# Row scatters and fetches of the first expert layer: which come in bursts of four and which in pairs, each with a wait for landing

## The chip, the cores and the metric

The kernel runs on one core of one Trainium2 chip. The metric is the device time of one execution in microseconds. The core has five engines with instruction streams of their own: PE multiplies matrices (its weight loads are listed as PEld), DVE and ACT work on vectors, POOL is a slower vector engine that here also issues every indirect DMA (rows gathered or scattered through a list of row numbers), and SP issues the plain DMAs. Engines wait for each other, and for DMAs, on semaphores; a DMA raises its semaphore by 16 when it has landed.

## The reference

Four blocks, each a gated cross attention followed by a gated feed-forward layer, on 16 sequences of 256 rows of width 128 (4096 rows, 32 tiles of 128 rows). The part that the change touches is the feed-forward layer of the first block, in which each row goes to two of eight experts:

```python
x = x + tanh(g_xattn[0]) * attention0(layernorm(x), ctx, ctx)
# feed-forward layer 0
logits = x_flat @ gate_w.T
top_w, sel = top_k(softmax(logits), 2)
combine = sum(one_hot(sel, 8) * (top_w / sum(top_w))[..., None], axis=1)
h = gelu(einsum('th,ehf->tef', x_flat, W1) + b1)        # 128 -> 512
y = einsum('tef,efh->teh', h, W2) + b2                  # 512 -> 128
out = einsum('teh,te->th', y, combine) + shared_expert(x_flat)
x = x + tanh(g_ffn[0]) * out
...
# blocks 1, 2, 3 in the same way, with other feed-forward layers
```

## The kernel before

The first expert layer does not compute all experts for all rows. It sorts the rows by expert in HBM: every row of the 4096 is written twice to `sorted_x` (once for each expert chosen), the experts run over 71 sorted tiles of 128 rows, in 18 groups of four tiles (the last has three), their outputs go to `sorted_y`, and each row fetches its two outputs back and adds them, weighted, to `x`. The rows come in two halves of 16 tiles; within each half they are sorted by themselves, and only the groups in between hold rows of both.

**Scatters** (`moe_gpsimd`, L1471 to L1477, on POOL). 64 indirect DMAs, two for each of the 32 tiles, each of which writes 128 rows of 512 bytes from `xrows` to `sorted_x`. `sent` counts from 0 to 31 in each half. Whenever `sent` is a positive multiple of `BURST` (4), POOL first waits until all scatters of this half that were sent have landed. At the start of the second half `sent` is 0 again, and there is no wait there. After the last scatter POOL waits for both halves and computes the attention masks of the later blocks (`penalties`, L1424 to L1431).

**Loads and stores of groups** (`moe_sync`, on SP). SP loads groups 0 to 5 of `sorted_x` after the first half's scatters have landed. Before the load of group 6 it waits for the second half's:

```python
for h, pairs in enumerate((range(1, ALONE // 2), range(ALONE // 2, n))):
    if h:
        sp_.wait_ge(s_sc[0][1], CHOICES[0] * HT * 16)      # L332, L333
    with sp_.Fori(pairs[0], pairs[-1] + 1) as i:
        for s in range(2):
            ...
            load(i * 2 + s, s)                             # L321
            store(i * 2 + s - 2, s)                        # L324, L325
```

**The experts.** For each sorted tile DVE copies the weights of its expert into a ring (L1343 to L1346), PE multiplies up into `psS` (L1221), ACT applies gelu (L1278), PE multiplies down into `psO` (L1231); PE also transposes each group that was loaded (L1213), and DVE adds the bias for each group (`outputs`, L1380), after which SP stores it.

**Fetches** (`fetch` and `fetch_half`, L1435 to L1456, on POOL). When ten groups are stored (`SHARED`), the first half's rows are fetched: chunks `c` = 0 to 3, each with eight indirect DMAs (`m` = 0 to 7) from `sorted_y` to `xrows`. POOL waits at `m` = 4 for the first four of the chunk, and at `m` = 0 of chunks 1 to 3 for the chunk before. The second half's fetches (`c` from 4 on) are issued later, a few in each step of the stream that follows, without such waits.

**Combining** (`combine`, L1314 to L1329, on DVE). In groups 13 to 16 DVE adds one chunk of the first half's fetched rows to `x` each (L1325), when all eight fetches of the chunk have landed, and takes their statistics (L420). This stands in DVE's order ahead of that group's weight copies and bias. After the fourth chunk POOL computes inverse deviations from the statistics (`deviations`, L863 to L875), with which ACT and PE begin the next block's attention while the last tiles of experts run.

Of the kernel before, what the change touches and what calls it, by code (L numbers as in the profile page):

```python
# [26 lines left out]
NC = NT // CH  # L27
# [9 lines left out]
HT = NT // 2  # L37
# [8 lines left out]
ROWS3 = GROUPS[1] // 2 * CT  # L46
ZW = D + 4
YS = 5
BURST = 4
E2, F2 = 4, 256  # L50
EPS = 1e-5
NEG = -float(2 ** 100)
# [22 lines left out]
class Stage:  # L75


    def __init__(self, std=None, xn=None, xt=None, xnT=None, xs=None, kept=None, xa=None, ctx=None, kraw=None, vraw=None, kv=None, qp=None, qT=None, kblk=None, vblk=None, scores=None, mx=None, sub=None,
# [20 lines left out]
                 t=2 * NT, pT=2 * NT, o=NT, attnT=NT, y=NT, x=NT)  # L99
# [3 lines left out]
def build(nc, ins, out, sorted_x, sorted_y, sorted_z):  # L103
    ctx = ExitStack()
    with ctx:
# [400 lines left out]
        def spread_chunk(pool, c):  # L506

            s = c % 2
            pool.wait_ge(s_stat, NT + CH * (c + 1))
            if c > 1:  # L510
                pool.wait_ge(s_nr, c - 1)
            rows_ = st[:].rearrange("p (c t) s -> p c t s", c=NC)[:, c:c + 1]
            deviations(pool, rows_, lna[:, s:s + 1], lnd[:, s:s + 1], lnr[:, s:s + 1], lnb[:, s:s + 1], lnh[:, s:s + 1], s_dev)
# [907 lines left out]
        def penalties(pool):  # L1421

            pool.wait_ge(ld["mask"], 5 * 16)
            nc.gpsimd.tensor_scalar(pen1, mk1, 0.0, NEG, ALU.is_equal, ALU.mult).then_inc(s_pen, 1)  # L1424
            nc.gpsimd.tensor_scalar(bias2[:], mk2[:], 0.0, NEG, ALU.is_equal, ALU.mult).then_inc(s_pen, 1)
            nc.gpsimd.tensor_scalar(pen3[:], mk3[:], NEG, None, ALU.mult).then_inc(s_pen, 1)
            nc.gpsimd.tensor_scalar(pkp, kp3[:], NEG, None, ALU.mult).then_inc(s_pen, 1)
            pool.wait_ge(s_pen, 4)
            for qt in range(QT):
                nc.gpsimd.tensor_tensor(bias1[:, :, qt, :], bias1[:, :, qt, :], pen1, ALU.add).then_inc(s_pen, 1)  # L1430
                nc.gpsimd.tensor_tensor(bias3[:, :, qt, :], pkp, pen3[:, qt, :].rearrange("p (a k) -> p a k", a=1).broadcast_to([P, B, SK]),  # L1431
                                        ALU.add).then_inc(s_pen, 1)
            pool.wait_ge(s_pen, 8)

        def fetch(pool, r, c, part):  # L1435

            nch = CHOICES[r]
            nt, s, k = CH * nch, c % 2, c // 2
            if k and part[0] == 0:
                pool.wait_ge(s_ga[r][s], k * nt * 16)  # L1440
            if r == 0 and c >= NC // 2 and part[0] == 0:
                pool.wait_ge(*FF[0].x(NC + c - NC // 2 + 1))
            at = c * nt % NT
            for m in part:
                if c < NC // 2 and m == BURST:
                    pool.wait_ge(s_ga[r][s], (k * nt + m) * 16)
                if c < NC // 2 and m == 0 and c:
                    pool.wait_ge(s_ga[r][1 - s], (c + 1) // 2 * nt * 16)
                nc.gpsimd.indirect_dma_start(fetched[:, at + m, :], None, sorted_y[0:SHARED * CT if c < NC // 2 else TOTAL[0] * P], bass.IndirectOffsetOnAxis(rows[:, c * nt + m:c * nt + m + 1], 0)).then_inc(s_ga[r][s], 16)  # L1449

        def fetch_half(pool, r, h, chunks):

            for s in range(2):
                pool.wait_ge(s_st[r][s], SHARED // 2 * 16)
            for cc in chunks:
                fetch(pool, r, h * (NC // 2) + cc, range(CH * CHOICES[r]))  # L1456

        def moe_gpsimd(pool, r):

            spread_chunk(pool, NC - 1)  # L1460
            pool.wait_ge(ld["ffn0"], (2 * (E0 + 1) + 1) * 16)
            nc.gpsimd.tensor_tensor(bs0[:], b2[:, E0, :], tg[:, LAYERS:LAYERS + 1].broadcast_to([P, D]), ALU.mult).then_inc(s_bs, 1)
            pool.wait_ge(s_bs, 1)
            for c in range(NC):
                pool.wait_ge(s_nr, c + 1)
                xc = x[:, c * CH:(c + 1) * CH, :]
                nc.gpsimd.tensor_tensor(xc, xc, bs0[:].rearrange("p (t d) -> p t d", t=1).broadcast_to([P, CH, D]), ALU.add).then_inc(s_bs, 1)
            pool.wait_ge(s_rt[r], ROWS_AT[r])
            pool.wait_ge(ld["zero"], ROWS // CT * 16)
            pool.wait_ge(ld["blank"], 3 * 16)  # L1470
            for t in range(NT):  # L1471
                for m in range(CHOICES[0]):
                    at = t * CHOICES[0] + m
                    sent = at % (CHOICES[0] * HT)
                    if sent and sent % BURST == 0:
                        pool.wait_ge(s_sc[0][t // HT], sent * 16)
                    nc.gpsimd.indirect_dma_start(sorted_x, bass.IndirectOffsetOnAxis(rows[:, at:at + 1], 0), xrows[:, t, :], None).then_inc(s_sc[0][t // HT], 16)  # L1477
            for h in range(2):
                pool.wait_ge(s_sc[0][h], CHOICES[0] * HT * 16)
            penalties(pool)  # L1480
            fetch_half(pool, r, 0, range(NC // 2))

        def scatter_rows(pool, h, tiles):
# [3 lines left out]
            for t in tiles:  # L1487
                k = h * HT + t
                if t and t % BURST == 0:
                    pool.wait_ge(s_sc[1][h], t * 16)  # L1490
# [717 lines left out]
        def stream_gpsimd(pool):  # L2208
# [23 lines left out]
            for n in range(FIRST, FINAL):  # L2232
                cq, cf = query_norm(n), ffn_norm(n)
                lastq, lastf = query_norm(n - 1), ffn_norm(n - 2)
                if cq is not None:
                    pool.wait_ge(*((s_bn1, CH * (cq + 1)) if cq < NC else (s_bnq, CH * (cq - NC + 1))))
                if cf is not None:
                    pool.wait_ge(s_bnf, CH * (cf + 1))
                if cq is not None and cq >= NC // 2 or cf is not None:
                    spread(n, ("query", cq) if cq is not None else ("ffn", cf))  # L2240
                if early_scatter_at(n) is not None:
                    scatter_rows(pool, 0, early_scatter_at(n))
                if 0 <= 2 * (n + AHEAD) - 2 < OWN_SHIFT and 2 * (n + AHEAD) - 2 not in own_units:
                    shift(2 * (n + AHEAD) - 2)
                if lastf is not None and NC <= lastf < 2 * NC:
                    add_row(("ffn", lastf), b2c[:], s_b2)
                if lastq is not None:
                    add_row(("query", lastq), bx[:, layer(2 * lastq) - 1, :], s_bx)
                if 0 <= 2 * (n + AHEAD) - 1 < OWN_SHIFT:
                    shift(2 * (n + AHEAD) - 1)  # L2250
                if n == 1 - AHEAD:
                    for s in range(2):
                        pool.wait_ge(s_st[0][s], GROUPS[0] // 2 * 16)
                for c, m in fetch_at(n):
                    fetch(pool, 0, c, range(m, m + 1))
                if scatter_at(n) is not None:
                    scatter_rows(pool, 0, scatter_at(n))
# [54 lines left out]
        @block.gpsimd  # L2312
        def _(pool):
            pool.wait_ge(ld["ctx"], 16)
            pool.wait_ge(ld["first"], 2 * 16)
            pool.wait_ge(ld["att0"], 6 * 16)
            pool.wait_ge(s_vz, 1)
            att_gpsimd(pool, 0)
            moe_gpsimd(pool, 0)
            stream_gpsimd(pool)  # L2320
            last_experts_gpsimd(pool)
# [66 lines left out]
```

## Time and profile before

| | |
|---|---|
| three runs | 1079.41, 1074.51 and 1079.14 us, median 1079.14 |
| the profiled execution | 1075.96 us, of which the span from the first to the last instruction is 1074.0 us |
| busy share of the span | PE 86%, PEld 70%, DVE 69%, ACT 62%, POOL 58% |
| scatters to `sorted_x` (L1477) | 216.9 to about 319 us after the start |
| first half's fetches (L1449) | 369.9 to about 426.5 us |
| mean granted clock of PE | 0.946 of full speed |

Times in the rows below are microseconds from the start of the span, except mean durations in ns where a column says so. A busy share is a mean over the whole execution; what sets the end is read from the waits in a stage.

### The profile page before, as it was taken

The page shows a single profiled execution, that of the slowest core. Times are in us where ns is not written, and L with a number is a line of the kernel's source. Part 1 is how long each engine was busy: PE and PEld are TensorE (multiplying, and loading weights), DVE is VectorE, ACT ScalarE, POOL GpSimd, SP SyncE. Part 2 cuts the span into 40 slices and gives each one's busy share as a digit, 9 for nine tenths or more (in the row PEclk, how much of TensorE's full clock was granted, in tenths as well). Part 3 has the DMA queues.
Part 4 walks back from the last instruction along what each step waited for, and adds up shares of the span by engine and source line. Part 5 has one row for each costly group of instructions (what it writes and reads, how often), then busy time and mean ns, then how long its engine had stood idle before and what let it go on. Part 6 is the DMA issues. An engine that isn't in the chain of part 4 may idle for free.

```text
span 1074.0 us, 22118 instructions
## 1 busy us (share of the span) xinstructions
PE 920.7 (86%) x7691; PEld 748.1 (70%) x7691; DVE 738.2 (69%) x1613; ACT 661.9 (62%) x1581; POOL 622.4 (58%) x697
## 2 busy tenths in 40 slices
PE   2799999894878996788799999999999988648995
PEld 1576777574878996665677676777777766437995
DVE  6799995652457675679999895555555567736774
ACT  2677776441554664578688886666655565436884
POOL 0477775456665154588868675444555465632775
PEclk9899999997898998889899999999999998858998
DMA  9970000011331232010000000000500000020311
GB/s 245 317 227 2 2 1 2 1 35 43 102 97 51 73 106 70 23 35 24 18 2 2 2 2 2 1 1 2 175 3 2 1 2 1 24 76 19 104 53 40
DMA packets 62288, 53.30 MB, mean 50 GB/s; under 512 B 7491, under 2 KB 54979, under 8 KB 61988
## 3 DMA queue, kind: packets, MB, share of 16 engines
q1 hardware_dynamic: 55588, 38.33, 12.5%
q0 software_dynamic: 6592, 13.58, 4.0%
q8 instruction: 62, 1.02, 0.4%
q14 instruction: 46, 0.38, 0.1%
HBM read 33.14 MB, written 21.99 MB: 51 GB/s over the span
## 4 chain that ended last, share of the span: by engine, by line
PE 40%; DVE 8%; POOL 7%; issue 6%; ACT 5%; DMA 3%; DVEq 0%; POOLq 0%; SPq 0%; ACTq 0%
PE psT L1815 7%; PE psO L1878 5%; PE psS L1870 5%; PE psS L1221 4%; PE psS L1804 3%; PE psO L1829 3%; POOL xrows L1449 2%; PE psS L1231 2%; DMA xrows<-sorted_y,rows 2%; POOL out_dram L1502 2%; DVE mx L2089 2%; PE psO L1231 2%; PE psO L1836 2%; PE psO L1770 1%; PE psM L1852 1%
## 5 line engine op out<-in xcount | busy, mean ns | idle before, releaser
L2213 POOL TENSOR_TENSOR ring<-ring,mx 128x1024 f32<-128x1024 f32 x85 | 162.3, 1915 | 100.2 <-DVE mx L2089 100.1
L1965 ACT ACTIVATE pT<-psT 128x512 f32<-128x512 f32 x192 | 114.6, 597 | 126.4 <-PE psT L1815 126.4
L1278 ACT ACTIVATE pT<-psS,b1copy 128x128 f32<-128x128 f32 x468 | 133.9, 370 | 79.6 <-PE psS L1221 79.5
L1221 PE MATMUL psS<-ring 128*128 128x128 f32 x936 | 132.4, 288 | 20.9 <-DVE ring L1346 17.6
L1815 PE MATMUL psT<-ident,ring 128*128 128x128 f32 x768 | 125.8, 288 | 19.3 <-ACT pT L1965 9.3
L1221 PEld LDWEIGHTS psS<-ring 128*128 128x128 f32 x936 | 121.5, 203 | 23.8 <-DVE ring L1346 20.0
L1815 PEld LDWEIGHTS psT<-ident,ring 128*128 128x128 f32 x768 | 87.2, 145 | 65.9 <-issue 35.3
L2081 DVE TENSOR_TENSOR ring<-psS,bias 128x1024 f32<-128x1024 f32 x96 | 112.6, 1215 | 9.0 <-PE psS L1804 7.3
L2089 DVE TENSOR_REDUCE mx<-ring 128x16 f32<-128x1024 f32 x96 | 112.2, 1209 | 0.0
L1343 DVE COPY ring<-w 128x512 f32 x117 | 54.9, 469 | 73.2 <-PE psO L1231 52.1
L1449 POOL DMA_INDIRECT xrows<-sorted_y,rows x64 | 67.2, 1050 | 64.8 <-DMA sorted_y<-pT 33.0
L1477 POOL DMA_INDIRECT sorted_x<-xrows,rows x64 | 62.8, 981 | 53.2 <-DMA sorted_x<-xrows,rows 23.2
L830 POOL TENSOR_TENSOR ring<-ring,rden 128x1024 f32<-128x1024 f32 x32 | 63.0, 1969 | 40.2 <-DVE rden L764 40.2
L1231 PE MATMUL psO<-ring,pT 128*128 128x128 f32 x568 | 78.0, 282 | 0.8 <-ACT pT L1278 0.8
L1231 PEld LDWEIGHTS psO<-ring,pT 128*128 128x128 f32 x568 | 72.2, 199 | 1.2 <-ACT pT L1278 1.2
L2151 DVE TENSOR_TENSOR x<-psO,x 128x512 f32<-128x512 f32 x16 | 11.1, 692 | 86.0 <-PE psO L1878 86.0
L1878 PE MATMUL psO<-w,xrows 128*128 128x128 f32 x512 | 59.9, 275 | 0.0
L2006 ACT ACTIVATE xn<-x,lnrb 128x128 f32<-128x128 f32 x144 | 59.0, 487 | 0.0
L1878 PEld LDWEIGHTS psO<-w,xrows 128*128 128x128 f32 x512 | 58.4, 192 | 0.1
L676 ACT ACTIVATE pT<-psT 128x512 f32<-128x512 f32 x64 | 38.1, 596 | 32.3 <-PE psT L579 31.5
L1870 PE MATMUL psS<-w 128*128 128x512 f32 x128 | 57.6, 592 | 0.0
L1346 DVE COPY ring<-w 128x512 f32 x117 | 53.4, 457 | 0.1
(323 smaller groups left out, 2148.9 us busy)
## 6 DMA issues: line engine op xcount, KB each, us to landing
w<-w_dram SPq DMA_DIRECT2D x34, 256.0 KB, 5.9
sorted_x<-late SPq DMA_DIRECT2D x18, 256.0 KB, 3.8
ring<-sorted_x SPq DMA_DIRECT2D x18, 256.0 KB
sorted_y<-pT SPq DMA_DIRECT2D x17, 256.0 KB, 2.6
sorted_z<-blank_dram SPq DMA_DIRECT2D x2, 1584.0 KB, 10.1
x<-sorted_z SPq DMA_DIRECT2D x5, 264.0 KB, 4.0
xnT<-sorted_z SPq DMA_DIRECT2D x5, 264.0 KB, 3.2
ctxz<-ctxz_dram SPq DMA_DIRECT2D x1, 1056.0 KB, 5.6
```

The source lines that it names most:

```text
L830: nc.gpsimd.tensor_tensor(buf, buf, rd.broadcast_to([P, 2, SK, NP]), ALU.mult).then_inc(q.prob.sem, 1)
L1221: mm = nc.tensor.matmul(psS[:, j % 2, f * P:(f + 1) * P], wcopy[:, j % 4, 0, f, :], xgT[:, s, t * P:(t + 1) * P], start=True, stop=True)
L1231: mm = nc.tensor.matmul(moe_out[r][:, bank, t * P:(t + 1) * P], hs[:, j % 2, f, :], wcopy[:, j % 4, 1, f, :], start=(f == 0), stop=(f == n ...
L1278: op = nc.scalar.activation(hs[:, j % 2, f, :], psS[:, j % 2, f * P:(f + 1) * P], func, bias=b1copy[:, j % 4, f:f + 1])
L1449: nc.gpsimd.indirect_dma_start(fetched[:, at + m, :], None, sorted_y[0:SHARED * CT if c < NC // 2 else TOTAL[0] * P], bass.IndirectOffsetO ...
L1815: mm = nc.tensor.transpose(psT[:, i * P:(i + 1) * P], ring[:, u % NS, p * P:(p + 1) * P], ident[:])
L1870: nc.tensor.matmul(psS[:, k, :], w21[:, e, f * P:(f + 1) * P], xf[c % 2], start=True, stop=True).then_inc(s_up, 1)
L1878: mm = nc.tensor.matmul(psB[:, t * P:(t + 1) * P], fourT[:, i % 2, k, t * P:(t + 1) * P], w22[:, e, f, :], start=(k == 0), stop=(k == 3))
L1965: nc.scalar.activation(pT[:, u % 2, 4 * h:4 * h + 4, :].rearrange("p a q -> p (a q)"), psT[:, :], ACT.Exp).then_inc(s_pT, 1)
L2081: nc.vector.tensor_tensor(ring[:, u % NS, :].rearrange("p (g h k) -> p g h k", g=NG, h=GH), psS[:, :, qt * 256:(qt + 1) * 256].rearrange(" ...
L2089: nc.vector.tensor_reduce(mx[:, u % 4, 0:NH], ring[:, u % NS, :].rearrange("p (h k) -> p h k", k=SK), AXX, ALU.max).then_inc(s_max, 1)
L2213: nc.gpsimd.tensor_tensor(rows_, rows_, mx[:, u % 4, 0:NH].rearrange("p h -> p h ()").broadcast_to([P, NH, SK]), ALU.subtract).then_inc(s_ ...
```

## The change

The second half's scatters get a wait for landing after every two in place of every four; the first half's scatters keep theirs after four. The first half's fetches get a wait at `m` = 2, 4 and 6 of each chunk in place of `m` = 4. Nothing else differs, and no work is added or removed.

```diff
-BURST = 4
+BURST, PAIR = 4, 2
...
             for m in part:
-                if c < NC // 2 and m == BURST:
+                if c < NC // 2 and m and m % PAIR == 0:
                     pool.wait_ge(s_ga[r][s], (k * nt + m) * 16)
...
                     sent = at % (CHOICES[0] * HT)
-                    if sent and sent % BURST == 0:
+                    if sent and sent % (PAIR if t >= HT else BURST) == 0:
                         pool.wait_ge(s_sc[0][t // HT], sent * 16)
```

## Rows read from the trace of the kernel before

**Rows 1.** Waits of SP's own queue: line, releaser, total us, times, longest.

```profile
SPq L333 <- DMA sorted_x<-xrows,rows: 10.3, 1, 10.3
```

**Rows 2.** Chain that ended last, 316 to 322 us: start, duration, what.

```profile
316.82 2.23 DMA sorted_x<-xrows,rows
319.38 2.77 DMA ring<-sorted_x
```

**Rows 3.** PE timeline, both resumptions after scatters: start, us; in brackets idle before, releaser.

```profile
272.33 1.08 PE L1213 MATMUL psT<-ident,ring 128*128 128x128 f32 x4 [17.34 <-DMA ring<-sorted_x]
...
322.19 1.12 PE L1213 MATMUL psT<-ident,ring 128*128 128x128 f32 x4 [5.54 <-DMA ring<-sorted_x]
```

**Rows 4.** POOL timeline: first scatter after a wait, start of second half, last.

```profile
225.23 0.95 POOL L1477 DMA_INDIRECT sorted_x<-xrows,rows  x1 [2.92 <-DMA sorted_x<-xrows,rows]
...
263.32 0.96 POOL L1477 DMA_INDIRECT sorted_x<-xrows,rows  x1 [1.54 <-DMA sorted_x<-xrows,rows]
...
268.37 0.96 POOL L1477 DMA_INDIRECT sorted_x<-xrows,rows  x1 [0.30 <-issue]
...
274.64 0.95 POOL L1477 DMA_INDIRECT sorted_x<-xrows,rows  x1 [1.53 <-DMA sorted_x<-xrows,rows]
...
316.82 0.96 POOL L1477 DMA_INDIRECT sorted_x<-xrows,rows  x1 [0.30 <-issue]
```

**Rows 5.** Scatters from 266 us on, by line: idle before (us, times), landing.

```profile
  DMA sorted_x<-xrows,rows: 11.1, 7
...
DMA to landing us min/median/max: 2.2/2.2/2.2
```

**Rows 6.** POOL timeline: last penalty, first fetch, fetches after waits.

```profile
334.36 2.54 POOL L1431 TENSOR_TENSOR bias<-xrows,pen 128x1024 f32<-128x1024 f32 x1
369.94 1.12 POOL L1449 DMA_INDIRECT xrows<-sorted_y,rows  x1 [33.05 <-DMA sorted_y<-pT]
...
377.52 0.94 POOL L1449 DMA_INDIRECT xrows<-sorted_y,rows  x1 [2.70 <-DMA xrows<-sorted_y,rows]
...
391.20 0.94 POOL L1449 DMA_INDIRECT xrows<-sorted_y,rows  x1 [1.75 <-DMA xrows<-sorted_y,rows]
...
405.17 1.06 POOL L1449 DMA_INDIRECT xrows<-sorted_y,rows  x1 [1.80 <-DMA xrows<-sorted_y,rows]
...
419.88 0.94 POOL L1449 DMA_INDIRECT xrows<-sorted_y,rows  x1 [1.76 <-DMA xrows<-sorted_y,rows]
```

**Rows 7.** First half's fetches, by line: idle before (us, times), landing.

```profile
  DMA xrows<-sorted_y,rows: 16.0, 7
  issue: 7.3, 24
...
DMA to landing us min/median/max: 2.4/2.6/3.8
```

**Rows 8.** DVE timeline: a copy beside the last penalty, and the four combines.

```profile
334.60 2.31 DVE L1344 COPY b1copy<-b 128x4 f32 x1
...
390.38 2.32 DVE L1325 SCALAR_TENSOR_TENSOR x<-xrows,pw,x 128x128 f32<-128x128 f32 x8
...
399.02 2.31 DVE L1325 SCALAR_TENSOR_TENSOR x<-xrows,pw,x 128x128 f32<-128x128 f32 x8
...
412.50 2.32 DVE L1325 SCALAR_TENSOR_TENSOR x<-xrows,pw,x 128x128 f32<-128x128 f32 x8 [4.78 <-DMA xrows<-sorted_y,rows]
...
426.53 2.32 DVE L1325 SCALAR_TENSOR_TENSOR x<-xrows,pw,x 128x128 f32<-128x128 f32 x8 [3.24 <-DMA xrows<-sorted_y,rows]
```

**Rows 9.** POOL after the fourth combine.

```profile
429.90 0.29 POOL L863 TENSOR_TENSOR lna<-st 128x32 f32<-128x32 f32 x1 [5.32 <-DVE st L420]
```

**Rows 10.** Stretches: busy us of PE, PEld, DVE, ACT, POOL; granted clock, DMA share.

```profile
270.00:275.00 5.00, 1.99 (x8) 1.62 (x9) 0.00 (x0) 1.53 (x2) 2.86 (x4) 0.50 0.52 159
...
324.00:326.00 2.00, 2.00 (x13) 2.00 (x13) 0.00 (x0) 0.95 (x4) 1.92 (x2) 0.63 0.00 0
...
338.00:369.00 31.00, 31.00 (x281) 31.00 (x280) 19.79 (x76) 20.73 (x69) 0.00 (x0) 1.00 0.28 79
```

## The prediction

> **What bounds the kernel now.** A change that only adds waits on POOL matters if somebody waits for POOL in these two stages, so I read who does, before any durations.
>
> First the second half's scatters. SP's waits show that SP stands 10.3 us at L333, before the load of group 6, until those scatters have landed [rows 1]. The chain that ended last runs through the same place: the last scatter goes at 316.82, lands after 2.23, SP's load of group 6 follows at 319.38 and takes 2.77 [rows 2]. PE's timeline has the other end: it takes the group up at 322.19, after 5.54 us idle that this load ended [rows 3]. So the last scatter sets when PE goes on, and there is no slack in front of it.
>
> Then the first half's fetches. POOL waits 33.05 us for a store before the first one [rows 6]; that store follows from PE's groups, and in between, from 338 to 369 us, PE is busy for 31.00 of 31 us [rows 10]. So what delays PE at 322 us delays the first fetch as much. At the end of the stage DVE waits 4.78 us for the third chunk of fetched rows and 3.24 us for the fourth [rows 8], and after the fourth POOL waits for DVE's statistics of it before the next block can start [rows 9]. The first two combines had no such wait. So this stage, too, ends when the last fetch lands.
>
> The two stages are in series on one chain, and the sum adds them.
>
> **Second half's scatters.** Before, the 32 scatters have waits at `sent` = 4, 8, ... 28: seven, and the rows by line count seven [rows 5]. After, they have them at 2, 4, ... 30: fifteen. Eight more. A scatter after a wait starts 1.53 to 1.54 us after the end of the one before it, one without a wait 0.30 [rows 4]. A wait thus costs 1.24, and eight cost 9.9 us.
>
> Does a pair land sooner than four? From 263.32 to the next wait, in front of the one at 274.64, eight scatters go without one, since there is none at the start of the second half, and the wait behind these eight is 1.53, no longer than the 1.54 behind four [rows 4]. All landings known in this stretch are 2.2 us, minimum, median and maximum [rows 5]. So the landing counts from the last one sent, and I take 1.24 for a pair as well. Bounds of the eight: below 9.9 only if landing shortens with the number in flight (a rival below); upwards, the first half's first wait was 2.92 [rows 4], and if one of the eight is like it, that is 9.9 + 2.92 - 1.54 = 11.3 us. I take 9.9, by the nearest rows, the second half's own. Behind the waiting scatter on POOL stand the other scatters and the penalties; behind SP's wait stand the load of group 6 and the stores of groups 4 and 5.
>
> The penalties hold up DVE's copies: a copy of four elements per partition takes 2.31 us beside the last of them, which takes 2.54 [rows 6, 8]. This is no cover and no new cost: penalties and load of group 6 are released by the same landing and move by the same 9.9 us, so that they meet as now.
>
> PE's gap grows from 5.54 to some 15.5 us. What that does to its clock is seen after the first half's scatters: after 17.34 idle it goes on at a granted clock of 0.50, the lower of its two levels, 1.2 GHz [rows 3, 10]. After the present gap of 5.54 the mean from 324 to 326 us is 0.63 [rows 10], so some 1.5 of these 2 us are at the low level, and with the time from 322.19 on it lasts about 3.3 us. PE begins low as it is, and only a later recovery can cost. I take 0.5 us (one microsecond more at half speed), between nothing and 1.6, which is what the present 3.3 us cost.
>
> **First half's fetches.** Chunks of eight had one wait inside; now they have three. Four chunks make eight more; those at a chunk's start stay. The four inside waits are now 2.70, 1.75, 1.80 and 1.76 us [rows 6], on the mean 2.00, and a fetch without one starts after 0.30 (7.3 us in 24) [rows 7]; so eight cost 8 x 1.70 = 13.6 us. The low bound is eight of the shortest (1.75), 11.6 us; the high bound eight of 2.70, 19.2 us. Landings are spread here, 2.4 to 3.8 us [rows 7], since SP's loads and stores run beside them; I take the mean because the new waits fall at all phases of that traffic.
>
> The spread is what a rule on DMAs leaves out. The Trainium skill, page DMA: Bandwidth & Descriptors, section Anatomy of one DMA, gives a DMA issued from GpSimd a fixed 2.0 us and its bytes over 436 GB/s, for 64 KB an estimated 2.15 us whatever runs beside it. By that estimate fetches would cost like scatters, and the two stages together some 19 us in place of 23.5. The scatters' 2.2 us agrees with it, the fetches' 2.4 to 3.8 does not, so the rows stand.
>
> None of this is hidden by the work of PE and DVE, except at the first chunk. The stage now takes from 369.94 to 426.53 us [rows 6, 8], 14.1 us for a chunk; with two waits more it is 17.5. With the shift of 10.4 us (9.9 + 0.5) the first fetch goes at 380.3 and the first chunk is there at 397.8, before DVE comes to it at 390.38 + 10.4 = 400.8 [rows 8]. The second is there at 415.4, and DVE could take it at 409.4. Between the third combine's start and DVE's readiness for the fourth lie 426.53 - 3.24 - 412.50 = 10.8 us of work [rows 8], less than the 17.5 of a chunk; so DVE has caught up each time, and the last landing alone sets the start of what follows, as now: 426.53 + 10.4 + 13.6 = 450.5.
>
> **Sum.** 9.9 + 0.5 + 13.6 = 24.0 us on the profiled execution's 1075.96: 1100.0 us. That execution is 3.2 us under the median of the three runs, 1079.14, and 1.5 over the lowest; the median plus 24.0 would be 1103. I forecast 1100 us, 2.2% slower. By the bounds, 9.9 + 0 + 11.6 = 21.5 gives 1097.5, and 11.3 + 1.6 + 19.2 = 32.1 gives 1108.1.
>
> **Rivals.** *Pairs land sooner, so that the waits all but vanish (not slower).* With a wait after every two, less is in flight, and if landing shortened with that, the waits that are there now would shrink, too: there are 14 (7 and 7), and 30 after. The present ones are worth 7 x 1.24 = 8.7 and 16.0 - 7 x 0.30 = 13.9 us [rows 4, 7], 22.6 in all. The new sum falls below that when a wait is worth under 22.6 / 30 = 0.75 us on the mean, in place of 1.24 at the scatters; if it were worth nothing, the time would be 1075.96 - 22.6 = 1053 us. The point that decides is thus a scatter's landing of about 1.7 us in place of 2.2. Against it speak the eight in flight with the wait of four, and not one landing under 2.2 [rows 4, 5]. For it there is only the spread at the fetches [rows 7]. The Trainium skill, page DMA: Bandwidth & Descriptors, section Latency and other measured facts, says that HBM's access latency is the main part of a DMA's fixed cost of about 2 us, is 0.2 us on average and 2 us at high load, and that a lighter load makes the fixed cost smaller; by that rule this rival would come true. The scatters' constant 2.2 us, with SP's transfers beside them and without, does not bear it out. I give it 3 in 100.
>
> *Only one of the stages is paid.* If the collision with the penalties fell out so much shorter that it gave the scatters' delay back, or if the fetches' new waits were covered by experts still to compute, one stage alone would stay: 1075.96 + 9.9 = 1086 or + 13.6 = 1090. For it speaks that the first two combines do not wait now [rows 8]; against it that PE idles 5.54 us before group 6 and DVE 4.78 and 3.24 us before the third and fourth [rows 3, 8]. 7 in 100.
>
> *The fetches' waits all meet SP's traffic.* PE is slowed, so groups are stored and loaded over a longer time, beside more of the fetches. At 19.2 us and with the scatter stage's upper bounds that gives 1108 us. For it: 2.70 once in four inside waits; against it: 1.75 to 1.80 in the other three [rows 6]. 10 in 100.
>
> *The change doesn't do what it says*, because a wait is met when POOL reaches it: the same seven waits at 1.24 contradict that; it is the first rival's extreme and has no chance of its own.
>
> **How the numbers follow.** 80 in 100 for the sum, 10 for the dear fetches, 7 for one stage alone, 3 for the first rival. About 0.5%, 5.4 us, is what a measurement of this kernel can tell from no change. Slower by more than that are the sum, the dear fetches and the single stage: 0.97; of the first rival's 0.03 I give 0.01 to faster and 0.02 to within 0.5%. The range goes from 1094, which is the low bound of the sum less 3.5 us for the spread of runs (the profiled one and the median differ by 3.2), to 1108.
>
> **What would show it.** In the profile after: 15 waits of about 1.54 us among the second half's scatters and the last one near 326.7 us; SP at L333 some 20 us; PE's gap before group 6 about 15.5 us; the first fetch near 380.3; 15 waits among the 32 fetches; combines waiting from the second on, some 6 us there; the fourth combine near 450.5; and the same length from there to the end. The prediction is wrong if the waits come out near 0.30 us, if PE's gap stays near 5.5, if the first fetch does not move, or if the stretch behind the fourth combine shortens by several us.

## The result, and the profile after

| | before | after |
|---|---|---|
| median, us | 1079.27 (1074.51 to 1081.66, 10 runs) | 1104.85 (1103.14 to 1108.66, 10 runs) |
| profiled execution, us | 1075.96 | 1107.79 |
| span, us | 1074.0 | 1105.8 |

The ratio is 1.0244, 95% interval 1.0225 to 1.0263: slower by 2.4%. The two medians differ by 25.6 us, the two profiled executions by 31.8: the one of before was 3.3 us under its median, the one of after 2.9 over. So the two traces side by side show more than the change costs, and the experiments below take that apart.

The answers to [rows 1 and 5] of the kernel after: SP's wait, then the scatters from 266 us on by line.

```profile
SPq L333 <- DMA sorted_x<-xrows,rows: 26.6, 1, 26.6
```

```profile
  DMA sorted_x<-xrows,rows: 30.9, 15
...
DMA to landing us min/median/max: 2.2/2.2/4.2
```

There are 15 waits, as the change says, but they are not 15 times 1.54, which would be 23.1. Landings go up to 4.2 us, and the waits together took 30.9 - 11.1 - 8 x 0.30 = 17.4 us more where 9.9 was forecast. The landing line of [rows 5] can't be held against that: it covers two scatters only, the last two of the first half, which went before SP's loads. From 268.3 us on the trace of before has no landing of a scatter at all. POOL's timeline after shows which waits are long; of each long wait the scatter sent last before it stands ahead of it.

```profile
271.04 0.96 POOL L1477 DMA_INDIRECT sorted_x<-xrows,rows  x1 [0.31 <-issue]
275.13 0.96 POOL L1477 DMA_INDIRECT sorted_x<-xrows,rows  x1 [3.13 <-DMA sorted_x<-xrows,rows]
...
283.92 0.96 POOL L1477 DMA_INDIRECT sorted_x<-xrows,rows  x1 [0.30 <-issue]
287.06 0.96 POOL L1477 DMA_INDIRECT sorted_x<-xrows,rows  x1 [2.18 <-DMA sorted_x<-xrows,rows]
288.33 1.04 POOL L1477 DMA_INDIRECT sorted_x<-xrows,rows  x1 [0.30 <-issue]
291.85 0.96 POOL L1477 DMA_INDIRECT sorted_x<-xrows,rows  x1 [2.48 <-DMA sorted_x<-xrows,rows]
...
296.91 0.95 POOL L1477 DMA_INDIRECT sorted_x<-xrows,rows  x1 [0.30 <-issue]
301.41 0.96 POOL L1477 DMA_INDIRECT sorted_x<-xrows,rows  x1 [3.55 <-DMA sorted_x<-xrows,rows]
302.68 0.96 POOL L1477 DMA_INDIRECT sorted_x<-xrows,rows  x1 [0.30 <-issue]
306.19 0.96 POOL L1477 DMA_INDIRECT sorted_x<-xrows,rows  x1 [2.55 <-DMA sorted_x<-xrows,rows]
...
311.29 0.96 POOL L1477 DMA_INDIRECT sorted_x<-xrows,rows  x1 [0.30 <-issue]
315.39 0.96 POOL L1477 DMA_INDIRECT sorted_x<-xrows,rows  x1 [3.15 <-DMA sorted_x<-xrows,rows]
...
335.41 0.96 POOL L1477 DMA_INDIRECT sorted_x<-xrows,rows  x1 [0.30 <-issue]
```

SP's timeline of the same stretch, that is, its loads of groups (L321) and stores (L325):

```profile
270.78 4.61 SPq L321 DMA_DIRECT2D ring<-sorted_x  x3
287.76 0.40 SPq L325 DMA_DIRECT2D sorted_y<-pT  x1
288.36 0.40 SPq L321 DMA_DIRECT2D ring<-sorted_x  x1
295.32 0.39 SPq L325 DMA_DIRECT2D sorted_y<-pT  x1
296.29 0.39 SPq L321 DMA_DIRECT2D ring<-sorted_x  x1
302.91 0.39 SPq L325 DMA_DIRECT2D sorted_y<-pT  x1
303.50 0.39 SPq L321 DMA_DIRECT2D ring<-sorted_x  x1
310.49 0.39 SPq L325 DMA_DIRECT2D sorted_y<-pT  x1
```

Five of the six long waits stand behind a scatter that was sent within 0.8 us of an issue of SP (271.04 and 270.78, 288.33 and 288.36, 296.91 and 296.29, 302.68 and 302.91, 311.29 and 310.49). The sixth, behind 283.92, has no such neighbour. But from 284.6 to 285.7 us, while that scatter was under way, the DMA view has a packet of 16 KB on a queue that the profile lists as instruction, and none of SP's:

```profile
q8 instruction: 1, 0.02, 5.4%
```

The nine waits that are not shown are 1.53 to 1.55.

Then PE's resumption, the first fetch, the fetches by line, and the combines, which answer to [rows 3 and 6 to 9].

```profile
340.69 1.12 PE L1213 MATMUL psT<-ident,ring 128*128 128x128 f32 x4 [21.74 <-DMA ring<-sorted_x]
```

```profile
390.14 1.12 POOL L1449 DMA_INDIRECT xrows<-sorted_y,rows  x1 [34.68 <-DMA sorted_y<-pT]
...
461.77 0.28 POOL L863 TENSOR_TENSOR lna<-st 128x32 f32<-128x32 f32 x1 [4.83 <-DVE st L420]
```

```profile
  DMA xrows<-sorted_y,rows: 31.0, 15
```

```profile
410.57 2.32 DVE L1325 SCALAR_TENSOR_TENSOR x<-xrows,pw,x 128x128 f32<-128x128 f32 x8
...
424.09 2.32 DVE L1325 SCALAR_TENSOR_TENSOR x<-xrows,pw,x 128x128 f32<-128x128 f32 x8 [4.80 <-DMA xrows<-sorted_y,rows]
...
441.86 2.32 DVE L1325 SCALAR_TENSOR_TENSOR x<-xrows,pw,x 128x128 f32<-128x128 f32 x8 [7.67 <-DMA xrows<-sorted_y,rows]
...
458.41 2.31 DVE L1325 SCALAR_TENSOR_TENSOR x<-xrows,pw,x 128x128 f32<-128x128 f32 x8 [5.16 <-DMA xrows<-sorted_y,rows]
```

PE's gap grew from 5.54 to 21.74 us, and combines wait from the second on. The fourth starts 31.9 us later than in [rows 8]; the span is 31.8 us longer. Of that, 1.4 us is there when SP issues its first load (270.78 against 269.35); the rest arises from there to the fourth combine, and nothing behind gives any of it back.

### The profile page after: what moved, and what is told of

The parts are those of the page before. It is cut to its first block and busy times, and to the rows that moved or that the text cites. A ratio compares the mean times of both kernels' runs of the same rounds, so it can differ in the third digit from the quotient of the medians.

```text
span 1105.8 us, 22118 instructions
## 1 busy us (share of the span) xinstructions
PE 923.8 (84%) x7691; PEld 752.3 (68%) x7691; DVE 737.7 (67%) x1613; ACT 661.2 (60%) x1581; POOL 623.7 (56%) x697
## 5 line engine op out<-in xcount | busy, mean ns | idle before, releaser
L1221 PE MATMUL psS<-ring 128*128 128x128 f32 x936 | 135.0, 292 | 31.1 <-DVE ring L1346 28.7
L1221 PEld LDWEIGHTS psS<-ring 128*128 128x128 f32 x936 | 123.8, 207 | 34.0 <-DVE ring L1346 31.1
L1231 PE MATMUL psO<-ring,pT 128*128 128x128 f32 x568 | 80.4, 288 | 0.3 <-ACT pT L1278 0.3
L1231 PEld LDWEIGHTS psO<-ring,pT 128*128 128x128 f32 x568 | 74.8, 205 | 0.5 <-ACT pT L1278 0.5
L2151 DVE TENSOR_TENSOR x<-psO,x 128x512 f32<-128x512 f32 x16 | 11.1, 692 | 86.0 <-PE psO L1878 86.0
```

The costliest lines, as they stand in the source:

```text
L1221: mm = nc.tensor.matmul(psS[:, j % 2, f * P:(f + 1) * P], wcopy[:, j % 4, 0, f, :], xgT[:, s, t * P:(t + 1) * P], start=True, stop=True)
L1231: mm = nc.tensor.matmul(moe_out[r][:, bank, t * P:(t + 1) * P], hs[:, j % 2, f, :], wcopy[:, j % 4, 1, f, :], start=(f == 0), stop=(f == n ...
```

## The experiments

Theory: a scatter lands late when SP's loads and stores run beside it, and a wait behind every second scatter meets that more often than one behind every fourth. Rivals: it is the pair as such that lands late; or the experts' vector work beside the scatters, not SP's transfers. No run tests a third, the packets of the instruction queues; what the traces say of them is told where they bear on a reading. Times of before differ a little from job to job (1079.1 to 1081.5); each run is compared with those of its own job.

**One stage at a time.** Scatters in pairs alone, and fetches in pairs alone. Against the changed kernel:

```diff
 # scatter_pairs: fetches as before
-                if c < NC // 2 and m and m % PAIR == 0:
+                if c < NC // 2 and m == BURST:
 # fetch_pairs: scatters as before
-                    if sent and sent % (PAIR if t >= HT else BURST) == 0:
+                    if sent and sent % BURST == 0:
```

> Only the second half's scatters wait in pairs; the fetches stay in bursts of four. Theory (SP's transfers beside a pair's last scatter make its landing longer): the same 15 waits with some 31 us of idle in all as in the changed kernel (11.1 in 7 before), PE's gap before group 6 about 22 us, and 18 to 20 us more than before, 1095 to 1099 us. The prediction's own price (eight waits at 1.24): 15 waits at 1.54, 10 us more, 1087 to 1090.

> Only the fetches wait in pairs; the scatters stay in bursts of four. If the two stages simply add up: 12 to 13 us more than before, 1088 to 1092 us, with 15 waits of some 31 us in all among the fetches. If the longer scatter stage had changed what the fetches meet: under 9 or over 16 us more.

Scatters in pairs: 1095.05 us against 1080.63, ratio 1.0127 (1.0101 to 1.0153), which is 14.4 us by the medians. Fetches in pairs: 1090.12 us, ratio 1.0079 (1.0056 to 1.0103), 9.5 us. PE's timeline has the gap ahead of group 6, with scatters in pairs

```profile
339.40 1.11 PE L1213 MATMUL psT<-ident,ring 128*128 128x128 f32 x4 [20.45 <-DMA ring<-sorted_x]
```

and with scatters in bursts

```profile
324.91 1.11 PE L1213 MATMUL psT<-ident,ring 128*128 128x128 f32 x4 [5.40 <-DMA ring<-sorted_x]
```

The prediction's price of the scatters, 1087 to 1090 us, is refuted by the first. The theory's figures there were too high: the 15 waits took 28.4 us in place of some 31, and the time grew by 14.4 in place of 18 to 20. The second is cheaper than both the prediction's 13.6 us and my 12 to 13; its stage goes from the first fetch to the fourth combine in 67.58 us:

```profile
374.25 1.27 POOL L1449 DMA_INDIRECT xrows<-sorted_y,rows  x1 [34.55 <-DMA sorted_y<-pT]
...
441.83 2.31 DVE L1325 SCALAR_TENSOR_TENSOR x<-xrows,pw,x 128x128 f32<-128x128 f32 x8 [7.01 <-DMA xrows<-sorted_y,rows]
```

Both stages are paid, and 14.4 + 9.5 = 23.9 comes near the 25.6 of both together.

**Bursts of four at other times.** Against the kernel before, only the second half's first burst is cut to two:

```diff
-                    if sent and sent % BURST == 0:
+                    if sent and sent % BURST == (BURST // 2 if t >= HT else 0):
```

> Bursts of four as before, but the second half's first burst has two, so that its waits come at 2, 6, 10, ... 30: eight waits, at other times against SP's loads and stores. Theory (traffic): at least two of the eight idle over 2.0 us, the first among them, since its last scatter goes beside SP's first loads near 270 us, and another near 309 us, beside a store; 3 to 6 us more than before. Rival (it is the pair itself that lands late): all eight at 1.53 to 1.57, and 1.2 us more than before.

1084.16 us against 1080.63 (10 and 13 runs), ratio 1.0031 (1.0011 to 1.0051), 3.5 us: what the theory gave. The interval reaches down to the rival's 1.2 us, so the time alone does not decide; the waits do. POOL's timeline: two of the eight waits are long, the first and the seventh.

```profile
274.37 0.95 POOL L1477 DMA_INDIRECT sorted_x<-xrows,rows  x1 [3.14 <-DMA sorted_x<-xrows,rows]
...
313.59 0.95 POOL L1477 DMA_INDIRECT sorted_x<-xrows,rows  x1 [2.23 <-DMA sorted_x<-xrows,rows]
```

The seventh stands behind a scatter sent 1.5 us behind a store, with a packet of an instruction queue beside it. So bursts of four have late landings, too, when the wait falls at another time. The pair as such is not needed for one.

**The kernel before once more.** Nothing edited.

> The kernel before, unchanged, profiled once more. If the profiled execution on which the prediction rests met SP's traffic less often than usual: at least one wait over 2 us among the second half's seven, and a time above 1078 us. If it was an ordinary one: seven waits of 1.53 to 1.81 us, 11.1 us in all.

1081.78 us, and POOL's timeline has four long waits among the seven, behind which PE's gap is 10.00 us:

```profile
288.31 1.03 POOL L1477 DMA_INDIRECT sorted_x<-xrows,rows  x1 [2.76 <-DMA sorted_x<-xrows,rows]
...
295.76 1.16 POOL L1477 DMA_INDIRECT sorted_x<-xrows,rows  x1 [2.64 <-DMA sorted_x<-xrows,rows]
...
303.28 0.96 POOL L1477 DMA_INDIRECT sorted_x<-xrows,rows  x1 [2.58 <-DMA sorted_x<-xrows,rows]
...
310.40 0.99 POOL L1477 DMA_INDIRECT sorted_x<-xrows,rows  x1 [2.29 <-DMA sorted_x<-xrows,rows]
```

```profile
326.05 1.11 PE L1213 MATMUL psT<-ident,ring 128*128 128x128 f32 x4 [10.00 <-DMA ring<-sorted_x]
```

The execution on which the prediction rests had none of these; with fetches in pairs, whose scatters wait as before, there was one (2.90). Its seven waits all happened to stand behind a scatter that was clear of SP's issues; the nearest was sent at 284.74, 0.72 us ahead of a store at 285.46, and its wait was 1.57. The longest, 1.81, has a packet of an instruction queue beside it.

**Scatters without SP beside them.** The changed kernel, with all loads behind the second half's scatters:

```diff
-            sp_.wait_ge(s_sc[0][0], CHOICES[0] * HT * 16)
+            for h in range(2):
+                sp_.wait_ge(s_sc[0][h], CHOICES[0] * HT * 16)
             for s in range(2):
                 load(s, s)
```

> The changed kernel, but SP loads the first groups only after the second half's scatters have landed, too, so that none of its loads and stores runs beside them. The time is longer, since PE begins the experts some 58 us later and has no gap in them. What is read is the 15 waits among the second half's scatters. Theory (traffic): all at 1.53 to 1.57 us, 23 us in all, and the last scatter of that half some 58 us after its first. Rival (the pair itself): several at 2 to 3.6 us as in the changed kernel, 28 us or more in all.

1141.63 us in one run. The scatters by line, from 272 us on:

```profile
  DMA sorted_x<-xrows,rows: 23.1, 15
...
DMA to landing us min/median/max: 2.2/2.2/2.2
```

All fifteen waits are 1.53 to 1.55, the price that the prediction used: 15 x 1.54 = 23.1. So the pair as such does not land late. But the experts' work is gone from beside the scatters as well, and from 268 to 328 us there is no packet of an instruction queue either, so this alone doesn't tell SP's transfers from DVE's copies or from those packets.

**SP's transfers without the experts.** In the arrangement above, eight loads of 256 KB while the scatters go; then the same with a store of 256 KB ahead of each load. The blocks are not used.

```diff
             sp_.wait_ge(s_sc[0][0], CHOICES[0] * HT * 16)
+            for i in range(8):
+                sp_.dma_start(xg[:, 0]..., ins["x"][i * CT:(i + 1) * CT]...).then_inc(s_idle, 16)
+                sp_.wait_ge(s_idle, (i + 1) * 16)
+            sp_.wait_ge(s_sc[0][1], CHOICES[0] * HT * 16)
 # with stores: ahead of each load, and both awaited
+                sp_.dma_start(sorted_y[i * CT:(i + 1) * CT, :]..., yb[:, 0]...).then_inc(s_idle, 16)
```

> As with all of SP's loads after the scatters, but while the second half's scatters go, SP loads eight further blocks of 256 KB of the input, one after the other, into a buffer that is not yet in use; PE, DVE and ACT do nothing for the experts in this time. Theory (SP's transfers themselves): of the first 8 to 10 waits, beside these loads, more than half over 1.8 us, and the rest, behind the last load, at 1.53 to 1.57. Rival (it was the experts' DVE copies beside the scatters, which were gone, too): all 15 at 1.53 to 1.57 us.

> As with the eight idle loads, but each load has a store of 256 KB to sorted_y issued just ahead of it, as SP has them in the changed kernel; both are awaited before the next two. DVE, PE and ACT still do nothing for the experts beside them, and what is stored is written again by the groups later. Theory (SP's transfers explain the whole length of the long waits): waits beside these pairs of transfers reach 3 us, against 1.60 to 2.56 beside single loads, and all behind them are 1.53 to 1.57. Rival (the longest waits, 3.1 to 3.6 us, need the experts' work beside them, too): none over 2.7.

With loads (1142.29 us, one run), which SP issues from 271.78 to about 291.2, POOL's timeline:

```profile
274.92 0.96 POOL L1482 DMA_INDIRECT sorted_x<-xrows,rows  x1 [1.91 <-DMA sorted_x<-xrows,rows]
...
278.74 0.96 POOL L1482 DMA_INDIRECT sorted_x<-xrows,rows  x1 [1.60 <-DMA sorted_x<-xrows,rows]
...
283.51 0.96 POOL L1482 DMA_INDIRECT sorted_x<-xrows,rows  x1 [2.56 <-DMA sorted_x<-xrows,rows]
...
287.34 0.96 POOL L1482 DMA_INDIRECT sorted_x<-xrows,rows  x1 [1.61 <-DMA sorted_x<-xrows,rows]
...
291.67 0.96 POOL L1482 DMA_INDIRECT sorted_x<-xrows,rows  x1 [2.11 <-DMA sorted_x<-xrows,rows]
```

The loads were quicker than I had reckoned, so five waits and not eight to ten fall beside them. All five are longer than 1.55, three of them over 1.8; the ten behind the last load's issue are 1.53 to 1.55. PE, DVE and ACT did nothing in this time, and of the instruction queues there is one packet of 8 KB. So SP's transfers suffice to make a scatter land late, and DVE's copies aren't needed.

With stores (1136.97 us, one run), the first two waits and the third:

```profile
273.10 0.95 POOL L1483 DMA_INDIRECT sorted_x<-xrows,rows  x1 [2.86 <-DMA sorted_x<-xrows,rows]
...
277.28 0.96 POOL L1483 DMA_INDIRECT sorted_x<-xrows,rows  x1 [1.96 <-DMA sorted_x<-xrows,rows]
...
281.02 0.95 POOL L1483 DMA_INDIRECT sorted_x<-xrows,rows  x1 [1.52 <-DMA sorted_x<-xrows,rows]
```

This one is inconclusive on the length. 2.86 is more than single loads gave, and over the rival's 2.7, but not the theory's 3. From the third wait on all but one are 1.52 to 1.55 though SP issues transfers until 294.88, and that one is 1.61: a pair takes 3.76 us and SP's two transfers 3.4 to 3.7, so the two run nearly in step, and the scatter sent last stays 1.5 to 2.3 us behind a load's issue. Of these pairs the first scatter, sent 0.2 to 1.0 us behind that issue, did land late (2.4 to 3.2 us), but nobody saw it, since the second, on time, landed last. So here it counted when a scatter went against SP's issue, not how much traffic there was. As to the waits of 3.1 to 3.6 us in the changed kernel: the one of 3.13 did not need DVE's copies, since DVE was busy for 0.00 us from 270 to 276. Beside the scatters of the other two, 3.55 and 3.15, runs a packet of an instruction queue as well as SP's transfer; what each adds stays open.

**Fewer waits.** Bursts of eight, in both halves' scatters and the fetches; and no waits at all among scatters and fetches, but for chunks 2 and 3 on the chunk two before:

```diff
 # eights
-                    if sent and sent % BURST == 0:
+                    if sent and sent % (2 * BURST) == 0:
-                if c < NC // 2 and m == BURST:
+                if False:
 # no_waits: both waits above and the one at m == 0 taken out
```

> Bursts of eight in both halves' scatters, and no wait inside a fetched chunk of eight. If a wait costs its idle and nothing is gained by it: four waits fewer in each half's scatters at 1.24 and four fewer in the fetches at 1.70, 16.7 us less than before, 1058 to 1062 us. Rival (with more sent without a wait the landings get longer, or PE and DVE become the bound at once): less than half of that, 1070 us or more.

> No waits for landing among the scatters of a half or among the fetches, but for the one of chunks 2 and 3 on the chunk two before them. If waits are mere idle time: the first half's scatters end 10 us sooner; the second half's gain is bounded by PE's gap of 5.5 us, the fetches' by DVE's waits of 8.0 us; some 23 us less than before, 1050 to 1056 us. Rival (landings get longer without the waits): less than the gain of bursts of eight.

Eights: 1059.28 us against 1080.63, ratio 0.9793 (0.9771 to 0.9815). No waits: 1051.53 us against 1079.10, ratio 0.9744 (0.9719 to 0.9769). Both times lie where they were expected, but against their own job's before both gain 4 to 5 us more than I had reckoned from the waits of the one execution, presumably because those were short ones. Without waits the scatters by line are

```profile
  issue: 18.9, 62
  DVE rows L969: 16.0, 1
  DMA sorted_x<-xrows,rows: 0.3, 1
...
DMA to landing us min/median/max: 2.2/2.2/3.3
```

All but the first go some 0.30 us behind the one before. The trace holds the landings of the first half's 32 only: 2.2 us in the median and 3.3 at most, no longer than the same 32 in the kernel before (2.2 and 3.6). How late the second half's landed is not known. PE has no gap ahead of group 6 any more, and no combine waits. Both versions beat both kernels, the one without waits by more.

## Why the prediction was right, and which steps were off

- *Both stages set the end, in series.* Right: each alone is paid (14.4 and 9.5 us), and the rival of one stage alone falls.
- *A wait among the scatters costs 1.24 us, at most 11.3 for eight.* This step failed: "The scatters' constant 2.2 us, with SP's transfers beside them and without". No row shows the "with": the two landings in [rows 5] are from before SP's loads, and the seven waits were all clear of SP's issues, so that they could not show what happens beside one. Nor were all seven 1.53 to 1.54, as the shown two are: one was 1.57 and one 1.81. PE's gap is 5.54, 5.40 and 10.00 us with bursts (mean 7.0) and 21.74 and 20.45 with pairs (21.1): 14.1 us in place of 9.9, and over the bound of 11.3. So the signs came late: the last scatter at 335.41 in place of 326.7, the first fetch at 390.14 in place of 380.3. What spoke against it stood in the same rows: the fetches' spread of 2.4 to 3.8 [rows 7], which I put down to SP's traffic, but for the fetches alone.
- *Eight more fetch waits cost 13.6 us.* The sign and the place were right, the size too high, and even the low bound of 11.6. From the first fetch to the fourth combine takes 56.59 [rows 6, 8], 57.95, 58.62 and 58.78 us with bursts (before, scatters in pairs, shifted bursts, before again; mean 58.0) and 68.27 and 67.58 with pairs (67.9): 9.9 us, 1.24 a wait. The price of an inside wait was not the error: the twelve of after are 2.01 on the mean. It was the term for the waits that were there already. Those 16.0 us in seven [rows 7] were short ones (17.6, 18.4 and 18.7 in the other three traces with bursts), and the three at a chunk's start, which were to stay, shrank from 8.0 us in before to 6.8 in after.
- *PE's clock costs 0.5 us.* Nothing that goes with the longer gap: from PE's resumption to the first fetch it is 49.34 us behind a gap of 5.40 (fetches in pairs) and 49.45 behind 21.74 (after). The 47.75 us of [rows 3, 6] were short for this kernel: before once more takes 49.43. That is 1.7 us of what the two profiled executions differ by, and not the change's.
- *The sum.* By these means 14.1 + 9.9 + 0 = 24.0 us, the forecast's number, and that is luck: two terms were off by some 4 us in opposite ways. The medians give 25.6. The rest of the distance from 1100 to 1104.85 is the 3.3 us by which the profiled execution lay under its median.
- *The rivals.* Pairs don't land sooner: no wait behind one is under 1.52. The fetches' waits did not all grow long: eleven of the 15 after are 1.7 to 1.9 us. It was the scatters that met SP's traffic more often. The page's estimate of some 2.15 us for a DMA of 64 KB whatever runs beside it (The Trainium skill, DMA: Bandwidth & Descriptors, section Anatomy of one DMA) holds for scatters with nothing beside them, 2.2 us fifteen times over, and not beside SP's transfers, up to 4.2.

## What to carry to other kernels

A wait for landing inside a run of DMAs that somebody stands waiting for costs its idle time each time, and here, where it protects nothing, fewer waits were time gained in both runs that tried it. Before a landing time is called constant, look which DMAs the figure covers (here two, of another stage), and when they went against the other queue's issues; waits out of step with it show nothing about waits in step. Where a price hangs on such timing, profile the kernel before a second time, since one execution can be the lucky one.

## What the runs showed of the hardware that was not expected

A scatter of 64 KB lands 2.2 us after its issue when alone, and up to 4.2 us after it beside SP's loads and stores of 256 KB. It went by when the scatter was sent. In the nine traces with such traffic, 22 of the second half's waits stand behind a scatter that went from 0.5 us ahead of an issue of SP to 1.0 us behind one, and 21 of these are over 1.8 us; of the other 70 three are. This stretch was found in the traces afterwards, and no run tested its ends.

Those three (2.18 in after, 2.23 with shifted bursts, 1.81 in before) each have a packet of 16 KB of an instruction queue beside the scatter. So such packets seem to make a scatter late as well; no run took them away, so this is not shown. Thirty-two scatters in a row without a wait and without SP beside them landed no later than in bursts of four.

And PE's clock: behind 21.74 us of idle it was granted half, as the stretches after show (busy us of PE, PEld, DVE, ACT and POOL, granted clock, DMA share),

```profile
340.00:343.00 3.00, 2.31 (x11) 2.31 (x12) 0.00 (x0) 0.60 (x1) 2.76 (x4) 0.50 0.64 183
343.00:345.00 2.00, 2.00 (x11) 2.00 (x11) 0.00 (x0) 1.14 (x4) 2.00 (x1) 0.50 0.00 0
```

and the way from there to the first fetch was only 0.1 us longer than behind a gap of 5.40.
